# Layer norms of a two-layer decoder: epsilon and the power -1/2 on GpSimd in place of a Newton chain on VectorE

## Chip, cores and metric

One core of a Trainium2 chip runs the whole kernel. Times are device microseconds of that core, the median of several runs. Engines are TensorE (PE; its weight loads are shown as PEld), VectorE (DVE), ScalarE (ACT), GpSimd (POOL) and SyncE (SP, which issues the transfers).

## The reference

The input x holds 32 sequences of 128 tokens by 128 features, with a context of 77 tokens each. Six sublayers follow each other, and a layer norm without learned weights stands behind each:

```
def _layernorm(x, axis=-1, eps=1e-05):
    m = jnp.mean(x, axis=axis, keepdims=True)
    v = jnp.var(x, axis=axis, keepdims=True)
    return (x - m) / jnp.sqrt(v + eps)
...
x = _layernorm(x + _L0_attn_ref(...))    # norm 1: causal attention, 16 heads
x = _layernorm(x + _L0_xattn_ref(...))   # norm 2: attention to the context
x = _layernorm(x + _L0_ffn_ref(...))     # norm 3: 8 experts, the best 2 weighted
x = _layernorm(x + _L1_attn_ref(...))    # norm 4: linear attention
x = _layernorm(x + _L1_xattn_ref(...))   # norm 5: sampled attention to the context
x = _layernorm(x + _L1_ffn_ref(...))     # norm 6: squared relu, five spiking steps
```

## The kernel before

Tokens of a sequence lie on the 128 partitions. The sequences are worked in eight groups of B = 4, so a norm covers 128 partitions by 4 sequences by 128 features, and its variances are a tile of 128 x 4 numbers. The work of a group is cut into two halves: the first (`first` on every engine) holds the two attentions and the experts with norms 1, 2 and 3; the second (`second`) holds the rest with norms 4, 5 and 6. The first half of group g+1 runs interleaved with the second half of group g. The program is therefore: the first half of group 0 alone, a loop of seven passes with both halves, and the second half of group 7 alone.

The order in which the steps of the two halves alternate is written out by hand in `schedule()` and is the same for all engines; each engine works its queue strictly in that order, and semaphores (`Signal`) join them. The step ("a1", i) is step i of the first attention, ("a2", i) of the second, ("m", i) of the experts; LAST is the last step of an attention. `after` says which steps of the second half follow which of the first. Those that matter here:

```
("a1", 8): ["norm4"], ("a1", 10): ["norm4b"], ("a1", 11): ["xT4"], ...
("a2", LAST): [("head", 15)], "xT2": [("head", 16)], ...
("m", 4): ["y5", "norm5"], ("m", 5): ["norm5b"], ("m", 6): ["xT5"], ... ("m", 13): ["out"],
```

A norm has three parts on VectorE. `moments` takes the statistics (L940, L944). `normalize` adds epsilon (L950), makes minus half of it (L951), seeds 1/sqrt from the bits (L952) and does three Newton steps of three instructions each (L955 to L957), all on 128 x 4 numbers; `link` makes each wait for the one before. Then four instructions (L960) scale the four sequences. For norms 4 and 5 `moments` and `normalize` are separate steps (norm4 and norm4b, norm5 and norm5b), for the others they follow each other directly. After a norm TensorE transposes the result (L453, steps xT1 to xT5), and ScalarE copies the transposes out of PSUM; norm 6 is stored instead.

GpSimd's queue holds, for each attention step i: the masked keys of step i + 2 (`mask_keys`, L843), then in the first attention the subtraction of the row maximum of chunk i - 1 (L870), at steps 9 and 13 the values (L833). In the second half it does the residual sums (L822) and the sums of weighted samples (L890, steps "head"). VectorE works in the same steps: L975 (bias) and L978 (row maximum) in the first attention, L1183 the weighting of samples, L1083 the sum over experts.

Of the kernel before, what the change touches and what calls it, by code (L numbers as in the profile page):

```python
# [9 lines left out]
I32 = mybir.dt.int32  # L10
# [4 lines left out]
P = 128  # L15
# [5 lines left out]
B = 4  # L21
# [12 lines left out]
SEED = 1597463007.0  # L34
NEWTON = 3
# [3 lines left out]
CHAIN = (91, 113)  # L39
# [137 lines left out]
def decoder(nc, a, out):  # L177
    NB = a["x"].shape[0]
    G = NB // B
    with ExitStack() as ctx:  # L180
# [135 lines left out]
        hvar = sb("hvar", [P, B])  # L316
        rs = sb("rs", [P, 2, B])
        nt = sb("nt", [P, 2, B])
# [59 lines left out]
        ln2_ready = signal("layer_norm2_ready", 3)  # L378
        gate_shifted = signal("gates_shifted", 1)
# [13 lines left out]
        NZ = 10  # L393
# [403 lines left out]
        def _(pool):  # L797
# [17 lines left out]
            pool.memset(mx[:, :, :], 0.0).then_inc(zeroed, 1)  # L815
            pool.wait_ge(w_loaded, 16 * NLOAD[0])
# [8 lines left out]
            def values(g, s, b):  # L825
# [9 lines left out]
                m.then_inc(vm_ready.sem, 1)  # L835

# [10 lines left out]
            def first(g, step):  # L847
# [15 lines left out]
                elif step[0] in ("a1", "a2"):  # L863
# [9 lines left out]
                    if i in (9, 13):  # L873
                        b = (i - 1) // 4
                        pool.wait_ge(wr(("PV", s, b - 2)), product_done(g, ("PV", s, b - 2)))
                        values(g, s, b)

            def second(g, step):
                if step == "xT3":
# [18 lines left out]
        def _(dve):  # L898
# [38 lines left out]
            def moments(g, src):  # L937
# [7 lines left out]
                link(g, m)  # L945

            def normalize(g, src, dst, ready):


                link(g, dve.tensor_scalar(vare[:, :], mv[:, :, 1], EPS, None, ALU.add))  # L950
                dve.tensor_scalar(hvar[:, :], vare[:, :], -0.5, None, ALU.mult)  # L951
                link(g, dve.tensor_scalar(rs[:, 0, :].bitcast(I32), vare[:, :].bitcast(I32), -0.5, SEED,  # L952
                                          ALU.mult, ALU.add))
                for n in range(NEWTON):
                    link(g, dve.tensor_tensor(nt[:, 0, :], rs[:, n % 2, :], rs[:, n % 2, :], ALU.mult))  # L955
                    link(g, dve.tensor_tensor(nt[:, 1, :], nt[:, 0, :], hvar[:, :], ALU.mult))  # L956
                    link(g, dve.scalar_tensor_tensor(out=rs[:, (n + 1) % 2, :], in0=nt[:, 1, :], scalar=1.5,  # L957
                                                     in1=rs[:, n % 2, :], op0=ALU.add, op1=ALU.mult))
                for b in range(B):
                    m = dve.tensor_scalar(dst[:, b, :], src[:, b, :], mv[:, b, 0:1], rs[:, NEWTON % 2, b:b + 1],  # L960
# [3 lines left out]
            def attention(g, s, i):  # L964
# [36 lines left out]
                if i == LAST:  # L1001
# [5 lines left out]
                    moments(g, ys)  # L1007
                    normalize(g, ys, xs, ln_ready)
# [369 lines left out]
```

## Time and profile before

| | |
|---|---|
| runs before | median 2114.15 us of 3 (2110.02 to 2116.19) |
| profiled execution, first to last instruction (span) | 2111.3 us |
| profiled execution, time beyond its span | not listed |
| TensorE matmul busy | 1788.0 us, 85% |
| VectorE busy | 1474.8 us, 70% |
| ScalarE busy | 1008.4 us, 48% |
| GpSimd busy | 574.8 us, 27% |

A row of a timeline gives the start in us from the first instruction, the busy time, the engine, the line of the kernel, the operation, what it writes and reads with sizes, and how many instructions were merged; the bracket gives the idle time of that engine just before and what ended it. Waits are attributed by semaphore events.

### The profile page before, as it was taken

How to read it: one execution, taken by the hardware profiler on the slowest of the kernel's cores; microseconds unless marked ns; L12 is line 12 of the kernel's file. 1: busy time of each engine (PE TensorE's matmuls, PEld its weight loads, DVE VectorE, ACT ScalarE, POOL GpSimd, SP SyncE). 2: the span in 40 equal slices, each digit the busy share in tenths (PEclk: the TensorE clock that was granted, in tenths of full speed). 3: DMA queues.
4: the chain of work that ended last, by engine and by line, in shares of the span. 5: the costliest groups of instructions: out<-in, count | busy, mean ns of one | idle time of the engine just before them, and what ended most of it. 6: DMA issues, size and time to landing. Idle time of an engine off the chain costs nothing. (4 is left out here: it accounts for less than half of the span.)

```text
span 2111.3 us, 46167 instructions
## 1 busy us (share of the span) xinstructions
PE 1788.0 (85%) x16160; PEld 1325.9 (63%) x16160; DVE 1474.8 (70%) x3791; ACT 1008.4 (48%) x1911; POOL 574.8 (27%) x817
## 2 busy tenths in 40 slices
PE   7889789987989879898898978898798987988593
PEld 4656667665766667666575666766576756766352
DVE  4545857678677777669676696767777786766565
ACT  4433466435663456524564346634475345642261
POOL 7203432033410633006220243204341062300020
PEclk9889989999999989999899999999899998999655
DMA  6000000000000000000000000000000000000000
GB/s 200 1 1 1 1 2 2 1 15 1 2 2 1 15 1 2 2 15 1 2 2 1 15 1 2 2 1 15 1 3 2 6 11 2 2 2 6 1 2 5
DMA packets 14696, 18.43 MB, mean 9 GB/s; under 512 B 1001, under 2 KB 11657, under 8 KB 14057
## 3 DMA queue, kind: packets, MB, share of 16 engines
q1 hardware_dynamic: 14440, 15.14, 2.4%
q8 instruction: 147, 2.41, 0.5%
q14 instruction: 109, 0.88, 0.1%
HBM read 13.04 MB, written 2.10 MB: 7 GB/s over the span
## 5 line engine op out<-in xcount | busy, mean ns | idle before, releaser
L780 ACT ACTIVATE hit<-ps,keys 96x512 bf16<-96x512 f32 x536 | 344.6, 680 | 117.5 <-PE ps L448 107.1
L843 POOL TENSOR_TENSOR KM<-kT,early 128x512 f32<-128x512 f32 (+1 forms) x256 | 222.9, 881 | 602.3 <-ACT kT L728 579.7
L448 PEld LDWEIGHTS ps<-tab,hit 96*128 96x128 bf16 x7680 | 298.3, 101 | 93.8 <-issue 35.6
L448 PE MATMUL ps<-uT,pick 96*96 96x512 f16 x640 | 289.7, 455 | 34.3 <-ACT hit L780 24.9
L890 POOL TENSOR_TENSOR scratch<-scratch 128x160 f32<-128x160 f32 x256 | 142.9, 559 | 637.8 <-DVE scratch L1183 637.8
L448 PE MATMUL ps<-pt,VM 96*128 96x128 f32 (+1 forms) x2048 | 289.2, 289 | 9.7 <-ACT pv L717 7.7
L448 PE MATMUL ps<-tab,hit 96*128 96x32 bf16 x7680 | 296.4, 180 | 0.0
L448 PEld LDWEIGHTS ps<-pt,VM 96*128 96x128 f32 (+1 forms) x2048 | 265.6, 203 | 16.6 <-ACT pv L717 12.6
L448 PE MATMUL ps<-xT,w_fc 128*128 128x512 f32 x512 | 241.4, 610 | 25.6 <-ACT hT L752 25.6
L752 ACT ACTIVATE hT<-ps 128x512 f32<-128x512 f32 x256 | 151.2, 597 | 233.2 <-PE ps L448 233.0
L448 PE MATMUL ps<-KM,qT 128*128 128x308 f32 (+1 forms) x512 | 232.2, 544 | 34.5 <-DVE Pq L982 10.9
L448 PEld LDWEIGHTS ps<-w_proj,hT 128*128 128x128 f32 x2048 | 235.9, 192 | 16.3 <-issue 16.3
L1183 DVE TENSOR_TENSOR scratch<-ps,w 128x320 f32<-128x320 f32 x256 | 124.5, 489 | 173.3 <-PE ps L448 173.1
L448 PE MATMUL ps<-w_proj,hT 128*128 128x128 f32 x2048 | 237.8, 275 | 0.0
L701 ACT ACTIVATE Pq<-Pq 128x512 f32<-128x512 f32 (+1 forms) x256 | 139.4, 545 | 180.7 <-POOL Pq L870 160.3
L492 PEld LDWEIGHTS ps<-early,Pq 128*77 128x77 f32 (+1 forms) x1024 | 125.4, 147 | 137.5 <-ACT pt L690 50.6
L492 PE MATMUL ps<-early,Pq 128*77 128x128 f32 (+1 forms) x1024 | 164.1, 284 | 52.9 <-ACT pt L690 39.9
L690 ACT COPY pt<-ps 128x512 f32<-128x512 f32 (+1 forms) x256 | 148.3, 579 | 113.0 <-PE ps L492 110.5
L448 PEld LDWEIGHTS ps<-xT,w_fc 128*128 128x128 f32 x512 | 86.7, 193 | 141.6 <-ACT hT L752 101.9
L870 POOL TENSOR_TENSOR Pq<-Pq,mx 128x512 f32<-128x512 f32 x128 | 138.9, 1085 | 133.4 <-DVE mx L978 133.2
L1083 DVE SCALAR_TENSOR_TENSOR xb<-ps,gw,xb 128x128 f32<-128x128 f32 x224 | 63.1, 344 | 91.1 <-PE ps L448 89.7
L448 PEld LDWEIGHTS ps<-KM,qT 128*128 128x128 f32 x512 | 81.8, 195 | 71.1 <-issue 24.7
(164 smaller groups left out, 2376.7 us busy)
## 6 DMA issues: line engine op xcount, KB each, us to landing
xin<-in_x_dram SPq DMA_DIRECT2D x8, 256.0 KB, 3.7
w_fc<-in_L_ffn_fc_w_dram SPq DMA_DIRECT2D x1, 2048.0 KB, 24.9
out_dram<-xs SPq DMA_DIRECT2D x16, 128.0 KB, 2.5
late<-in_late_dram SPq DMA_DIRECT2D x1, 1453.0 KB, 12.8
ctxin<-in_ctx_dram SPq DMA_DIRECT2D x8, 154.0 KB
hT<-in_mask_BxS_if_dram SPq DMA_DIRECT2D x1, 1232.0 KB, 13.2
bias<-in_c_bias_dram SPq DMA_DIRECT2D x1, 1024.0 KB, 9.7
pick<-in_c_pick_dram SPq DMA_DIRECT2D x1, 720.0 KB, 20.3
```

Of the source, the lines that this page charges most:

```text
L448: return pe.matmul(o, lhsT, rhs, start=start, stop=stop)
L492: m = pe.transpose(ap(("PT", s, k))[0:nk, n * P:(n + 1) * P], Pq[:, k % 4, n, 0:nk], ident[:, :])
L690: act.copy(dst, ap(name) if src is None else src).then_inc(em(name), 1)
L701: act.activation(Pq[:, k % 4, :, 0:nk], Pq[:, k % 4, :, 0:nk], ACT.Exp).then_inc(probs.sem, 1)
L752: act.activation(hT[:, e % 2, c, :], ap(name), ACT.Gelu).then_inc(em(name), 1)
L780: act.activation(hit[:, j % NHIT, :], ap(("hit", j))[0:NKP, :], ACT.Relu, bias=hitbias[:, :]).then_inc(em(("hit", j)), 1)
L843: pool.tensor_tensor(KM[:, i % 4, :, 0:nk], spread_rows(kT[:, b * nk:(b + 1) * nk], HC), headmask[:, c * HC:(c + 1) * HC].unsqueeze(2).bro ...
L870: pool.tensor_tensor(Pq[:, k % 4, :, :], Pq[:, k % 4, :, :], mx[:, k % 4, :].unsqueeze(2).broadcast_to([P, HC, P]), ALU.subtract)\
L890: pool.tensor_tensor(kvs[:, h % HH, 2 * p:2 * p + 2, :, :].rearrange("q b n e -> q (b n) e"), gwt[:, k % 4, :, :, 0, :].rearrange("q b n e ...
L1083: m = dve.scalar_tensor_tensor(out=ys[:, b, :], in0=ap(name)[:, b * P:(b + 1) * P], scalar=gw[:, b, e:e + 1], in1=(ys if e else xs)[:, b, ...
L1183: dve.tensor_tensor(gwt[:, k % 4, :, :, :, :].rearrange("q t n s e -> q t (n s) e"), src, bc(w, 2 * E), ALU.mult).then_inc(em(name), 1)
```

## The change

The mean and variance stay on VectorE. `moments` now signals GpSimd. GpSimd adds epsilon from a constant tile, waits for its own addition, and raises the sum to the power -0.5, again with a constant tile as exponent; `normalize` on VectorE waits for that and only scales. On GpSimd the pair stands, for norms 1 and 2, at the end of the attention's last step; for norm 3 at "end"; for norms 4, 5 and 6 at the steps norm4b, norm5b and out. Two memsets for the constant tile come at the start.

```
-CHAIN = (91, 113)
+CHAIN = (55, 77)
...
-        hvar = sb("hvar", [P, B])
-        rs = sb("rs", [P, 2, B])
-        nt = sb("nt", [P, 2, B])
+        rs = sb("rs", [P, B])
+        power = sb("power", [P, 2, B])
...
+            pool.memset(power[:, 0, :], -0.5).then_inc(zeroed, 1)
+            pool.memset(power[:, 1, :], EPS).then_inc(zeroed, 1)
+            pool.wait_ge(zeroed, NZ)
...
+            def inverse_deviation(g, var, done, n):
+                pool.wait_ge(var.sem, var.at(g, n))
+                pool.tensor_tensor(vare[:, :], mv[:, :, 1], power[:, 1, :], ALU.add).then_inc(done.sem, 1)
+                pool.wait_ge(done.sem, done.at(g, 2 * n - 1))
+                pool.tensor_tensor(rs[:, :], vare[:, :], power[:, 0, :], ALU.pow).then_inc(done.sem, 1)
...
+                    if i == LAST:
+                        inverse_deviation(g, var_ready, rs_ready, s)
+                elif step == "end":
+                    inverse_deviation(g, var_ready, rs_ready, 3)
...
+                if step in ("norm4b", "norm5b", "out"):
+                    inverse_deviation(g, var2_ready, rs2_ready, {"norm4b": 1, "norm5b": 2, "out": 3}[step])
...
             def moments(...):
                 ...
-                link(g, m)
+                m.then_inc(done.sem, 1)
...
             def normalize(...):
-                link(g, dve.tensor_scalar(vare[:, :], mv[:, :, 1], EPS, None, ALU.add))
-                dve.tensor_scalar(hvar[:, :], vare[:, :], -0.5, None, ALU.mult)
-                link(g, dve.tensor_scalar(rs[:, 0, :].bitcast(I32), vare[:, :].bitcast(I32), -0.5, SEED,
-                                          ALU.mult, ALU.add))
-                for n in range(NEWTON):
-                    link(g, dve.tensor_tensor(nt[:, 0, :], rs[:, n % 2, :], rs[:, n % 2, :], ALU.mult))
-                    link(g, dve.tensor_tensor(nt[:, 1, :], nt[:, 0, :], hvar[:, :], ALU.mult))
-                    link(g, dve.scalar_tensor_tensor(out=rs[:, (n + 1) % 2, :], in0=nt[:, 1, :], scalar=1.5,
-                                                     in1=rs[:, n % 2, :], op0=ALU.add, op1=ALU.mult))
+                dve.wait_ge(scaled.sem, scaled.at(g, 2 * n))
                 for b in range(B):
```

## Rows read from the trace of the kernel before

**Rows 1.** The page: busy us (share of the span) xinstructions.

```profile
PE 1788.0 (85%) x16160; PEld 1325.9 (63%) x16160; DVE 1474.8 (70%) x3791; ACT 1008.4 (48%) x1911; POOL 574.8 (27%) x817
```

**Rows 2.** Waits: engine, tile, line <- waited for: total us, times, longest.

```profile
PE ps L453 <- DVE xs L960: 46.4, 27, 6.1
```

**Rows 3.** Timeline around norm 2, second loop pass.

```profile
609.71 0.28 DVE L944 BATCH_NORM_AGGREGATE mv<-stats 128x2 f32<-128x6 f32 x3
...
612.27 1.11 DVE L960 TENSOR_SCALAR xs<-xb,mv,rs 128x128 f32<-128x128 f32 x4
...
613.51 1.11 PE L453 MATMUL ps<-early,xs 128*128 128x128 f32 x4 [1.21 <-DVE xs L960]
```

**Rows 4.** Timeline around norm 4, second loop pass.

```profile
481.75 1.04 POOL L870 TENSOR_TENSOR Pq<-Pq,mx 128x512 f32<-128x512 f32 x1
481.83 0.99 DVE L951 TENSOR_SCALAR hvar<-vare 128x4 f32<-128x4 f32 x1
...
482.75 1.04 POOL L843 TENSOR_TENSOR KM<-kT,early 128x512 f32<-128x512 f32 x1
482.82 0.63 ACT L701 ACTIVATE Pq<-Pq 128x512 f32<-128x512 f32 x1 [1.48 <-POOL Pq L870]
...
485.42 1.12 DVE L960 TENSOR_SCALAR xs<-xb,mv,rs 128x128 f32<-128x128 f32 x4
...
486.59 0.66 PE L453 MATMUL ps<-early,xs 128*128 128x128 f32 x4 [1.38 <-DVE xs L960]
...
487.93 1.04 POOL L870 TENSOR_TENSOR Pq<-Pq,mx 128x512 f32<-128x512 f32 x1 [4.14 <-DVE mx L978]
```

**Rows 5.** Timeline around norm 5, second loop pass.

```profile
640.32 0.28 DVE L944 BATCH_NORM_AGGREGATE mv<-stats 128x2 f32<-128x6 f32 x3
...
646.60 0.65 PE L453 MATMUL ps<-early,xs 128*128 128x128 f32 x4 [0.17 <-DVE xs L960]
```

**Rows 6.** Timeline around norm 1 of the first group.

```profile
67.39 0.28 DVE L944 BATCH_NORM_AGGREGATE mv<-stats 128x2 f32<-128x6 f32 x3
...
71.13 1.12 DVE L960 TENSOR_SCALAR xs<-xb,mv,rs 128x128 f32<-128x128 f32 x4
...
72.30 1.11 PE L453 MATMUL ps<-early,xs 128*128 128x128 f32 x4 [3.67 <-DVE xs L960]
```

**Rows 7.** Timeline behind norm 4 of the last group.

```profile
1969.44 1.11 PE L453 MATMUL ps<-early,xs 128*128 128x128 f32 x4 [5.51 <-DVE xs L960]
```

**Rows 8.** Timeline around norm 3 of the first group.

```profile
191.48 0.28 DVE L944 BATCH_NORM_AGGREGATE mv<-stats 128x2 f32<-128x6 f32 x3
...
195.92 1.11 DVE L960 TENSOR_SCALAR xs<-xb,mv,rs 128x128 f32<-128x128 f32 x4
...
197.11 1.10 POOL L822 TENSOR_TENSOR xb<-xin,rows 128x512 f32<-128x512 f32 x1 [1.64 <-DVE xs L960]
197.17 0.65 PE L453 MATMUL ps<-early,xs 128*128 128x128 f32 x4 [0.83 <-DVE xs L960]
```

**Rows 9.** GpSimd's groups by line and shape: xcount | busy us, mean ns | idle.

```profile
L870 POOL TENSOR_TENSOR Pq<-Pq,mx 128x512 f32<-128x512 f32 x128 | 138.9, 1085 | 133.4 <-DVE mx L978 133.2
...
L833 POOL TENSOR_TENSOR VM<-hT,rows 128x64 f32<-128x64 f32 x64 | 17.8, 302 | 4.4 <-ACT hT L690 4.4
...
L806 POOL MEMSET VM<- 128x4096 f32 x1 | 3.5, 3511 | 1.2 <-issue 1.2
...
L815 POOL MEMSET mx<- 128x16 f32 x1 | 0.1, 121 | 0.0
```

**Rows 10.** Timeline: VectorE's next work after norms 1, 6 and 3 in the loop.

```profile
525.85 0.49 DVE L1183 TENSOR_TENSOR scratch<-ps,w 128x320 f32<-128x320 f32 x1 [1.14 <-PE ps L448]
...
688.00 1.13 DVE L1083 SCALAR_TENSOR_TENSOR xb<-ps,gw,xb 128x128 f32<-128x128 f32 x4 [1.37 <-PE ps L448]
...
700.42 0.69 DVE L975 TENSOR_TENSOR Pq<-ps,bias 128x512 f32<-128x512 f32 x1 [2.82 <-PE ps L448]
```

**Rows 11.** Busy time by engine in stretches: PE, PEld, DVE, ACT, POOL, then granted clock.

```profile
609.00:613.00 4.00, 3.30 (x56) 2.09 (x52) 3.54 (x23) 3.24 (x5) 0.07 (x1) 0.50 0.02 6
```

More of the change, by code:

```diff
@@ L33 @@
 EPS = 1e-5
-SEED = 1597463007.0
-NEWTON = 3
 VN = 3
@@ L378, in decoder @@
         ln2_ready = signal("layer_norm2_ready", 3)
+        var_ready = signal("variance_ready", 3)
+        var2_ready = signal("variance2_ready", 3)
+        rs_ready = signal("inverse_deviation_ready", 6)
+        rs2_ready = signal("inverse_deviation2_ready", 6)
         gate_shifted = signal("gates_shifted", 1)
@@ L392, in decoder @@
         NLOAD = [0, 0]
-        NZ = 10
+        NZ = 12
         NPREP = 7
@@ L876, in first @@
                         values(g, s, b)
+                    if i == LAST:
+                        inverse_deviation(g, var_ready, rs_ready, s)
+                elif step == "end":
+                    inverse_deviation(g, var_ready, rs_ready, 3)
             def second(g, step):
-                if step == "xT3":
+                if step in ("norm4b", "norm5b", "out"):
+                    inverse_deviation(g, var2_ready, rs2_ready, {"norm4b": 1, "norm5b": 2, "out": 3}[step])
+                elif step == "xT3":
                     pool.wait_ge(ln_ready.sem, ln_ready.at(g, 3))
@@ L935, in per_batch, with moments @@
                 return t.unsqueeze(1).broadcast_to([t.shape[0], n, *t.shape[1:]])
-            def moments(g, src):
+            def moments(g, src, done, n):
                 for b in range(B):
@@ L944, in moments, with normalize @@
                     m = dve.bn_aggr(mv[:, b, :], stats[:, b, :])
[L945 to L958 removed]
+                m.then_inc(done.sem, 1)
+            def normalize(g, src, dst, ready, scaled, n):
+                dve.wait_ge(scaled.sem, scaled.at(g, 2 * n))
                 for b in range(B):
[L960 removed]
+                    m = dve.tensor_scalar(dst[:, b, :], src[:, b, :], mv[:, b, 0:1], rs[:, b:b + 1],
                                           ALU.subtract, ALU.mult)
@@ L1006, in attention @@
                     dve.wait_ge(em(("y", s, B - 1)), product_read(g, ("y", s, B - 1)))
-                    moments(g, ys)
-                    normalize(g, ys, xs, ln_ready)
+                    moments(g, ys, var_ready, s)
+                    normalize(g, ys, xs, ln_ready, rs_ready, s)
             def gates(g):
@@ L1089, in first @@
                     dve.wait_ge(stored.sem, stored.at(g, 0))
-                    moments(g, ys)
-                    normalize(g, ys, xs2, ln_ready)
+                    moments(g, ys, var_ready, 3)
+                    normalize(g, ys, xs2, ln_ready, rs_ready, 3)
                     assert links["x"] == CHAIN[0], links
@@ L1256, in second @@
                     residual(g, "y4", 1)
-                    moments(g, ys2)
+                    moments(g, ys2, var2_ready, 1)
                 elif step in ("norm4b", "norm5b"):
-                    normalize(g, ys2, xs2, ln2_ready)
+                    normalize(g, ys2, xs2, ln2_ready, rs2_ready, int(step[4]) - 3)
                 elif step == "scale5":
@@ L1286, in second @@
                     residual(g, "y5", 2)
-                    moments(g, ys2)
+                    moments(g, ys2, var2_ready, 2)
                 elif step == "square":
@@ L1294, in second @@
                 elif step == "out":
-                    moments(g, ys2)
-                    normalize(g, ys2, xs2, ln2_ready)
+                    moments(g, ys2, var2_ready, 3)
+                    normalize(g, ys2, xs2, ln2_ready, rs2_ready, 3)
                     assert links["y"] == CHAIN[1], links
```

## The prediction, written before the changed kernel was run

> **What bounds the kernel now.** I read the page's busy shares first: TensorE is busy 85% of the 2111.3 us span, VectorE 70%, GpSimd 27% [rows 1]. So TensorE's queue is nearly the clock of this kernel, and an edit on VectorE or GpSimd pays only where TensorE stands still for it. The view of waits prices exactly that: TensorE's transposes of a normalized tensor (L453) waited 46.4 us for L960, the last step of a norm, in 27 waits [rows 2]. There are 48 norms (six in each of eight groups), so 21 are hidden already. Then the timeline around each kind of norm shows how much of each wait is the Newton chain. I name the norms 1 to 6 by their order in the model: 1 and 2 after the two attentions of the first half, 3 its "end", 4, 5 and 6 (norm4b, norm5b, out) in the second half.
>
> The reader should see four patterns. Norm 2 in the loop: statistics end at 609.99, the twelve steps of the chain fill the time to the scaling at 612.27, and TensorE waits 1.21 us for the result [rows 3]. Norm 4 in the loop: its chain shares the time with GpSimd's work for the attention. L951, one of the twelve, takes 0.99 us beside GpSimd's L870, where the average step at norm 2 takes 2.28/12 = 0.19, the scaling starts at 485.42 and TensorE waits 1.38 us [rows 4]. Norm 5: only 0.17 us of waiting [rows 5]. And the places without a partner half, before the loop and behind it, where TensorE waits 3.67 us [rows 6] or 5.51 us [rows 7].
>
> **The change, part by part.** Each norm loses twelve VectorE instructions between the statistics and L960: 2.28 us from the end of the statistics (609.71 + 0.28) to 612.27 [rows 3]. In their place stand a hand-over to GpSimd, an addition of 4 columns, a wait for it, a power of 4 columns, and a hand-over back. Hand-overs: GpSimd's L822 starts 0.08 us after L960 ends (195.92 + 1.11) [rows 8]; ScalarE's L701 starts 0.03 us after GpSimd's L870 (481.75 + 1.04) [rows 4]. I take 0.08 and 0.04, and 0.05 for GpSimd's wait on itself. The addition lies between a GpSimd memset of 16 columns, 0.12 us, and its two-input operation on 64 columns, 0.30 us [rows 9]; I take 0.20. Together about 0.4 us (0.3 where the hand-over to GpSimd is already past).
>
> The power appears nowhere in the trace. From below it can't beat the 0.12 us memset. From above I take GpSimd's longest instruction, the 3.51 us memset [rows 9]; a software routine could exceed even that. Four columns are little work, but a power is a logarithm, a product and an exponential. A two-input step on 64 columns takes 0.30 and on 512 columns 1.09 us [rows 9]; a power of 4 columns is, I judge, equivalent to a few hundred columns of simple steps, so I take the middle of those two, P = 0.7 us. The new stretch is then 1.1 us against 2.28: 1.18 saved where nothing else interferes.
>
> The Trainium skill (GPSIMD Engine Reference, section "Elementwise — side-by-side cycle accounting") puts GpSimd at about half VectorE's speed on a two-input operation. The 1.09 us of L870 for 512 columns is in line with that. By that ratio the addition would take about 0.38 us (an estimate from the page and the 0.19 us of an average VectorE step), and the sum would shrink by 13 x 0.18 = 2.3 us.
>
> Now by place, with P = 0.7:
> - Norm 2, seven loop passes: GpSimd is idle there, so min(1.18, TensorE's wait of 1.21) = 1.18 each [rows 3]; 8.3 us.
> - Norm 4, seven passes: GpSimd's queue holds the shift L870 of the same attention step ahead of the new pair, and it ends at 482.79. L843, the next key mask, now stands behind the pair. So L960 can start at 482.79 + 0.3 + 0.7 = 483.8 instead of 485.42, 1.6 earlier; TensorE can take 1.38 of it [rows 4]; 9.7 us. VectorE comes free 1.6 earlier too. The delayed L843 is covered: GpSimd idles 4.14 us before its next L870 [rows 4].
> - Norm 5, seven passes: statistics end at 640.60 and GpSimd is idle, so the result is ready before VectorE comes for it; TensorE gains its whole 0.17 [rows 5]; 1.2 us.
> - Exposed norms: norm 2 of the first group, norm 3 of the last loop pass, norms 4, 5 and 6 of the last group (the last one sets the end itself). Waits of the kind of [rows 7], longer than the saving: 5 x 1.18 = 5.9 us.
> - Norm 1 of the first group: 67.67 to 71.13 is 3.46, because GpSimd's masks run beside it. Now they run behind: 3.46 - 1.1 = 2.4 us, within TensorE's 3.67 [rows 6].
> - Norm 3 of the first group: 191.76 to 195.92. The shortening is 3.1, but GpSimd's L822 reaches its turn 1.64 earlier at most (its idle time) [rows 8]; I count 1.5 us.
> - Nothing: norm 1 in the loop (VectorE idles 1.14 us before L1183 anyway), norm 6 (1.37 before L1083), norm 3 (2.82 before L975) [rows 10]. If the new stretch grew past 2.28 us plus those covers, these 20 places would start to pay. Two more memsets on GpSimd and its wait at the start cost 0.12 us each [rows 9], under the weights' loading; uncovered they would cost 0.3 us once.
>
> Sum: 8.3 + 9.7 + 1.2 + 5.9 + 2.4 + 1.5 = 29.0 us off the span of 2111.3. The profile gives no time for that execution beyond its span; the runs' median, 2114.15, lies 2.85 above it, which I leave as it is. 2114.15 - 29.0 = 2085.
>
> How the sum depends on P: each 0.1 us costs 1.3 us (13 places) up to P = 0.93, where norm 4 uses up its 1.38 and joins; from there 2.0 us (20 places). At 0.93 the sum is 26.0, so it reaches zero at P = 0.93 + 26.0/20 = 2.2 us. At 0.12 it is about 33, the time 2081. At 3.5: 1.3 x 20 = 26 us lost, some 1 from norm 3 of the first group and some 5 where the covers of [rows 10] run out, so 2146.
>
> What would come late next? At norm 2, TensorE's transposes are followed by products that wait for nothing of VectorE's; at norm 4 both TensorE and VectorE move forward together, and GpSimd and ScalarE wait for these two. So I count the gains as kept.
>
> **Rivals.**
> 1. The power is slow, and the kernel is slower. Place: the 13 waits of norm 2 and the exposed norms, and norm 4. For it: a function GpSimd has not run here, done in software for 128 partitions; nothing in the profile caps it. Against it: only 4 columns, when 512 columns of a simple operation take 1.09 us. It decides from P = 2.2; at 3.5 the time is 2146, beyond that more than 20 us more per 1 us.
> 2. The power is middling, P between 1.2 and 2.2: gains of 21 to 0, time 2094 to 2114. At 1.7, 2104.
> 3. The gaps close but the time comes back in the loop. Norms 2 and 4 in the loop hold 18 of the 29 us, and TensorE there also waits for ScalarE and for VectorE's other work. If half comes back the time is 2094, if all, 2103. For it: 70% of VectorE's time is filled, and norm 4 lies in a stretch where three engines alternate. Against it: the waits after norm 4 (GpSimd's 4.14 us) all trace back to L960.
> 4. A first use of the power costs a load once, at 67.7 us, on an exposed norm. Nothing in the trace shows one; bounded by GpSimd's longest instruction it is 0 to 3.5 us, so up to 2089. The Trainium skill (GPSIMD Engine Reference, section "Instruction dispatch") states some 6 us for the first call of a freshly loaded kernel; by that the time would be 2091. It changes the size, not the sign.
> 5. Upside: TensorE's granted clock is 0.50 (its 1.2 GHz level) from 609 to 613 around norm 2 [rows 11], after waits of that stretch. If shorter waits let it rise sooner, the 3.3 us busy there could fall towards half, 1 us or so in each of seven passes: down to 2078.
>
> **How the numbers follow.** Forecast, with rivals 4 and 5 as its edges (2078 to 2096): 0.58. Rival 2: 0.12. Rival 3: 0.12. Rival 1: 0.18. A measurement of this kernel tells apart about 0.3%, 6.3 us, so "faster" means under 2107.8. Rival 2 gives two thirds of its chance to faster, one third to no change; rival 3 nearly all to faster; of rival 1 a little (P just above 2.2) is no change. Faster 0.76, same 0.07, slower 0.17. The range: the lower end is the lower bound of P with part of rival 5, 2077; the upper end must cover rivals 2 and 3 and the near part of rival 1 (P about 2.6, 20 x 0.4 = 8 us lost): 2122. Left out are some 0.04 below and 0.14 above. The forecast's own range is 2078 to 2096.
>
> **What would show each step.** In the changed profile: the duration of the GpSimd power (0.7 expected, 2.2 decides); 1.1 us from the statistics' end to L960's successor at norm 2; TensorE's waits for normalized tensors fallen from 46.4 us to about 20; at norm 4 the pair right behind L870 and the 0.99 us stretches gone; VectorE's busy time down by its 576 chain instructions. I am wrong if the power is long, if GpSimd reaches the pair late (a wait ahead of it in its queue), or if the waits vanish and others grow by as much.

## The result, and the profile after

The changed kernel takes 2094.45 us (median of 4 runs, 2091.82 to 2096.47), the kernel before beside it 2114.77 us (2110.02 to 2116.19). The ratio is 0.9913, 95% interval 0.9891 to 0.9936: 20.3 us faster, or 13.5 to 23.1 us by the interval, where 29.0 were forecast. Measured again on another occasion it gave 2094.57 us and a ratio of 0.9923 (0.9900 to 0.9946).

The busy shares of the page after (busy us, share of the span of 2094.7 us, instructions) answer to [rows 1]:

```profile
PE 1795.9 (86%) x16160; PEld 1328.7 (63%) x16160; DVE 1376.4 (66%) x3215; ACT 1009.0 (48%) x1911; POOL 632.7 (30%) x915
```

VectorE lost 576 instructions and 98.4 us of busy time, GpSimd gained 57.9 us. TensorE, with the same 16160 matmuls, is busy 7.9 us longer than before. That is the first sign that something besides the norms has changed: TensorE's granted clock, as the table below shows.

The view of waits after (engine, tile, line <- waited for: total us, times, longest) answers to [rows 2]:

```profile
DVE xs L967 <- POOL rs L845: 64.7, 41, 2.4
...
PE ps L454 <- DVE xs L967: 30.1, 19, 5.2
```

TensorE's wait for normalized tensors fell from 46.4 to 30.1 us, and from 27 waits to 19. A new wait stands ahead of it: VectorE now waits for GpSimd's result at L967 in 41 norms.

GpSimd's two new groups after (by line and shape: xcount | busy us, mean ns | idle ahead of them), and then the power by its source line (shortest/median/longest ns, first and last start):

```profile
L845 POOL TENSOR_TENSOR rs<-vare,power 128x4 f32<-128x4 f32 x48 | 48.7, 1014 | 3.8
...
L843 POOL TENSOR_TENSOR vare<-mv,power 128x4 f32<-128x4 f32 x48 | 9.7, 201 | 787.1 <-DVE mv L960 787.1
```

```profile
L845 POOL TENSOR_TENSOR rs<-vare,power x48: 1006/1017/1027, 66.0 to 2089.8; 128x4 f32<-128x4 f32 x48
```

The power, P in the prediction, takes 1.02 us in each of 48 places, the first one too. The addition takes 0.20, as taken from [rows 9].

Norm 2 after, second loop pass (start us, duration us, instruction, [idle before it <- what ended the wait]), answers to [rows 3]:

```profile
604.17 0.28 DVE L960 BATCH_NORM_AGGREGATE mv<-stats 128x2 f32<-128x6 f32 x3
...
604.53 0.20 POOL L843 TENSOR_TENSOR vare<-mv,power 128x4 f32<-128x4 f32 x1 [0.99 <-DVE mv L960]
...
604.81 1.02 POOL L845 TENSOR_TENSOR rs<-vare,power 128x4 f32<-128x4 f32 x1
...
605.87 1.12 DVE L967 TENSOR_SCALAR xs<-xb,mv,rs 128x128 f32<-128x128 f32 x4 [1.41 <-POOL rs L845]
...
607.11 1.11 PE L454 MATMUL ps<-early,xs 128*128 128x128 f32 x4 [0.34 <-DVE xs L967]
```

From the end of the statistics (604.17 + 0.28) to the scaling at 605.87 it is 1.41 us, against 2.28 in [rows 3]: 0.08 to GpSimd, 0.20, 0.08 of GpSimd waiting for itself, 1.02, and 0.04 back. TensorE's wait fell by the same 0.87, from 1.21 to 0.34.

Norm 4 after, second pass, answers to [rows 4]:

```profile
473.46 1.04 POOL L880 TENSOR_TENSOR Pq<-Pq,mx 128x512 f32<-128x512 f32 x1
474.46 0.20 POOL L843 TENSOR_TENSOR vare<-mv,power 128x4 f32<-128x4 f32 x1
...
474.74 1.02 POOL L845 TENSOR_TENSOR rs<-vare,power 128x4 f32<-128x4 f32 x1
...
475.73 1.04 POOL L853 TENSOR_TENSOR KM<-kT,early 128x512 f32<-128x512 f32 x1
...
475.80 1.83 DVE L967 TENSOR_SCALAR xs<-xb,mv,rs 128x128 f32<-128x128 f32 x4 [2.41 <-POOL rs L845]
...
477.68 0.66 PE L454 MATMUL ps<-early,xs 128*128 128x128 f32 x4 [0.76 <-DVE xs L967]
```

The pair stands right behind the shift L880, as forecast. But the key mask L853, which ran beside the Newton chain before, now runs beside the scaling, and the scaling takes 1.83 us instead of 1.12. It is not slowed evenly: of its four instructions (L967) the first takes 1.06 us and ends 0.08 us behind the mask, the other three take 0.33 us each, as they do with no neighbour (each of the four starts before the one ahead of it has ended, so 1.11 us in all). The first one is held until the mask is done.

Norm 1 of the first group after answers to [rows 6]; it shows the same: a scaling of 1.93 us where it was 1.12 (masks beside it).

```profile
66.05 1.02 POOL L845 TENSOR_TENSOR rs<-vare,power 128x4 f32<-128x4 f32 x1
...
67.04 1.36 POOL L853 TENSOR_TENSOR KM<-kT,early 128x308 f32<-128x308 f32 x2
...
67.11 1.93 DVE L967 TENSOR_SCALAR xs<-xb,mv,rs 128x128 f32<-128x128 f32 x4 [1.42 <-POOL rs L845]
...
69.09 0.76 PE L454 MATMUL ps<-early,xs 128*128 128x128 f32 x4 [3.66 <-DVE xs L967]
```

Norm 3 of the first group after answers to [rows 8]: two masks and then four short operations on the values run from the scaling's start, and the scaling takes 2.57 us.

```profile
189.31 2.04 POOL L853 TENSOR_TENSOR KM<-kT,early 128x512 f32<-128x512 f32 x2
...
189.37 2.57 DVE L967 TENSOR_SCALAR xs<-xb,mv,rs 128x128 f32<-128x128 f32 x4 [1.40 <-POOL rs L845]
...
192.44 0.60 PE L454 MATMUL ps<-early,xs 128*128 128x128 f32 x4
```

**Where the 16.6 us of the two profiled spans went.** I cut both executions at the ends of the 48 norms' statistics. Each way holds the same work in every pass, so the ways can be compared one by one. Beside each stands how much of it TensorE spent at a granted clock of 0.50 (its 1.2 GHz level), us:

| way | passes | before, us (at 0.50) | after, us (at 0.50) | change |
|---|---|---|---|---|
| start to norm 1 | 1 | 67.7 (2.7) | 65.7 (0) | -2.0 |
| first group, norm 1 to norm 4 | 1 | 154.3 (24.6) | 151.5 (20.5) | -2.8 |
| norm 4 to norm 1 | 7 | 309.4 (71.7) | 302.5 (71.7) | -6.9 |
| norm 1 to norm 2 | 7 | 630.6 (48.7) | 634.0 (56.3) | +3.4 |
| norm 2 to norm 5 | 7 | 214.4 (57.2) | 208.4 (56.4) | -6.0 |
| norm 5 to norm 6 | 7 | 298.4 (0) | 295.7 (0) | -2.7 |
| norm 6 to norm 3 | 7 | 76.8 (0.5) | 76.8 (0.3) | 0.0 |
| norm 3 to norm 4 | 6 | 191.4 (13.1) | 195.3 (30.6) | +3.9 |
| last group, norm 3 to norm 6, and the rest | 1 | 168.2 (141.7) | 164.7 (144.3) | -3.5 |

The first line is not the change's doing: a second profiled execution of the kernel before reached norm 1 at 65.65 us, with nothing at the lower clock. The other falls make 21.9 us. Two ways grew, by 7.3 us together, and these are the two in which TensorE spent clearly more time at the lower clock (7.6 and 17.5 us). (The runs' medians differ by 20.3 us where this pair of profiled executions differs by 16.6; experiment 9 shows how far executions of the same code lie apart.) In the way from norm 3 to norm 4 it shows pass by pass. The stretch view of the kernel before (window; length, then busy us of PE, PEld, DVE, ACT, POOL, then granted clock):

```profile
694.20:725.34 31.14, 27.10 (x142) 18.48 (x140) 25.06 (x53) 15.25 (x31) 23.31 (x26) 1.00 0.01 2
445.01:477.55 32.54, 28.98 (x142) 19.67 (x142) 25.07 (x54) 15.25 (x31) 23.21 (x26) 0.95 0.01 2
```

And of the changed kernel:

```profile
687.45:721.07 33.62, 30.11 (x142) 20.22 (x142) 23.18 (x42) 15.25 (x31) 24.41 (x28) 0.90 0.01 2
438.14:469.50 31.36, 28.09 (x138) 18.89 (x138) 23.19 (x42) 15.04 (x31) 24.42 (x28) 0.95 0.01 1
```

At the same mean clock of 0.95 the changed kernel is 1.2 us shorter here (31.36 against 32.54). But another of its passes has 0.90 where one of the kernel before had 1.00, and there it is 2.5 us longer. In the order of the six passes the way holds 3, 0, 6, 3, 0 and 0 us at the lower clock before, and 3, 7, 3, 7, 7 and 3 after.

### The profile page after: what moved, and what is told of

Same layout as the page of the kernel before. It is cut to its first block and busy times, and to the rows that moved or that the text cites. A ratio compares the mean times of both kernels' runs of the same rounds, so it can differ in the third digit from the quotient of the medians.

```text
span 2094.7 us, 45283 instructions
## 1 busy us (share of the span) xinstructions
PE 1795.9 (86%) x16160; PEld 1328.7 (63%) x16160; DVE 1376.4 (66%) x3215; ACT 1009.0 (48%) x1911; POOL 632.7 (30%) x915
## 5 line engine op out<-in xcount | busy, mean ns | idle before, releaser
L843 POOL TENSOR_TENSOR vare<-mv,power 128x4 f32<-128x4 f32 x48 | 9.7, 201 | 787.1 <-DVE mv L960 787.1
L853 POOL TENSOR_TENSOR KM<-kT,early 128x512 f32<-128x512 f32 (+1 forms) x256 | 222.6, 879 | 31.5 <-ACT kT L729 20.9
L880 POOL TENSOR_TENSOR Pq<-Pq,mx 128x512 f32<-128x512 f32 x128 | 138.9, 1086 | 118.2 <-DVE mx L985 118.0
## 6 DMA issues: line engine op xcount, KB each, us to landing
w_fc<-in_L_ffn_fc_w_dram SPq DMA_DIRECT2D x1, 2048.0 KB, 23.1
```

What stands on the lines that cost most here:

```text
L843: pool.tensor_tensor(vare[:, :], mv[:, :, 1], power[:, 1, :], ALU.add).then_inc(done.sem, 1)
L853: pool.tensor_tensor(KM[:, i % 4, :, 0:nk], spread_rows(kT[:, b * nk:(b + 1) * nk], HC), headmask[:, c * HC:(c + 1) * HC].unsqueeze(2).bro ...
L880: pool.tensor_tensor(Pq[:, k % 4, :, :], Pq[:, k % 4, :, :], mx[:, k % 4, :].unsqueeze(2).broadcast_to([P, HC, P]), ALU.subtract)\
```

## The experiments

Each kernel is the changed one with one edit. Ratios are against the kernel before, with 95% intervals; "over the changed kernel" is against its 2094.45 us. My theory was that the new stretch (1.41 us) on the path explains the size, place by place. The rivals were a cost that goes on beyond the path (GpSimd's occupation as such), the scaling slowed by the key mask, and TensorE's clock.

**1. The power as a multiplication.** Same instruction, place and hand-overs, another operation. This kernel leaves out the inverse root, so its results are not the reference's; it prices the time of the power:

```diff
-                pool.tensor_tensor(rs[:, :], vare[:, :], power[:, 0, :], ALU.pow).then_inc(done.sem, 1)
+                pool.tensor_tensor(rs[:, :], vare[:, :], power[:, 0, :], ALU.mult).then_inc(done.sem, 1)
```

> GpSimd multiplies by -0.5 where the changed kernel raises to the power -0.5; queue, waits and sizes are the same, the normalized values are not the reference's. Theory A (the power's 1.02 us lies on the path where TensorE waits for a norm): the instruction falls to about 0.2 us. TensorE can take its remaining waits of 0.34 at norm 2 and 0.76 at norm 4 in seven passes (2.4 and 5.3 us), 0.8 at five exposed norms (4.1) and at the first group's (0.8): 12 to 13 us below the changed kernel's 2094.5, so near 2082. Rival B (the gains come from the work taken off VectorE and the power hardly matters): within 4 us of 2094.5. Rival C (TensorE has no other limit there and each of the 20 places gives its full 0.82): 16 us or more, 2078 or less.

Measured: 2066.22 us (2063.66 to 2068.19), ratio 0.9787 (0.9746 to 0.9827), 28.2 us under the changed kernel. Its timeline at norm 2:

```profile
589.55 0.20 POOL L845 TENSOR_TENSOR rs<-vare,power 128x4 f32<-128x4 f32 x1
...
589.78 1.11 DVE L967 TENSOR_SCALAR xs<-xb,mv,rs 128x128 f32<-128x128 f32 x4 [0.60 <-POOL rs L845]
```

The stretch is 0.60 us and TensorE waits no longer at norm 2. Here at most 0.34 us of waiting was left to save, yet the way from norm 2 to norm 5 shortened by 1.37 us a pass (198.8 against 208.4 in all), and its time at the lower clock fell from 8 to under 5 us a pass. In sum 324 us of this execution ran at the lower clock, against 380 in the changed kernel's. So the path alone (12 to 13 us, theory A) does not explain it. By its number the result belongs to rival C, but not by its mechanism: C has at most 0.82 us at each place, and norm 2 gave 1.37. Path and clock together come near the number (see experiment 9).

**2. The power twice.** The first result goes to a tile that nobody reads:

```diff
+                pool.tensor_tensor(spare[:, :], vare[:, :], power[:, 0, :], ALU.pow)
                 pool.tensor_tensor(rs[:, :], vare[:, :], power[:, 0, :], ALU.pow).then_inc(done.sem, 1)
```

> The power is computed twice, the first time into a spare tile, so the stretch between statistics and scaling grows from 1.41 to about 2.45 us. Theory A: 20 places pay about 1.02 us each (norm 2 and norm 4 in seven passes, five exposed norms, one in the first group), norms 1, 5, 6 and 3 in the loop stay covered: 20 us above 2094.5, about 2115, no gain left over the kernel before. This is the sum's break-even price of 2.2 us put to the test. Rival B: under 8 us above, near 2100.

Measured: 2124.91 us (2119.93 to 2126.10), ratio 1.0063 (1.0041 to 1.0084), 30.5 us over the changed kernel and slower than the kernel before. Timeline at norm 2, and at norm 4:

```profile
608.75 1.02 POOL L846 TENSOR_TENSOR spare<-vare,power 128x4 f32<-128x4 f32 x1
...
609.75 1.01 POOL L847 TENSOR_TENSOR rs<-vare,power 128x4 f32<-128x4 f32 x1
...
610.79 1.11 DVE L969 TENSOR_SCALAR xs<-xb,mv,rs 128x128 f32<-128x128 f32 x4 [2.39 <-POOL rs L847]
...
612.03 1.11 PE L455 MATMUL ps<-early,xs 128*128 128x128 f32 x4 [1.38 <-DVE xs L969]
```

```profile
480.53 1.82 DVE L969 TENSOR_SCALAR xs<-xb,mv,rs 128x128 f32<-128x128 f32 x4 [3.40 <-POOL rs L847]
...
482.41 0.66 PE L455 MATMUL ps<-early,xs 128*128 128x128 f32 x4 [1.74 <-DVE xs L969]
```

The stretch is 2.39 us and TensorE waits 1.38 and 1.74 us where it waited 1.21 and 1.38 in [rows 3, 4]: at P = 2.0 both kinds of norm are already worse than before. The way from norm 2 to norm 5 grew by 0.99 us a pass, as the path says. The way from norm 4 to norm 1 grew by 2.7 us a pass, with 17 us of each pass at the lower clock where the changed kernel has 10 on average: 1.0 for the path, and the rest goes with the clock. Theory A had 20 us over the changed kernel; 30.5 came.

**3. The twice-taken power in the covered norms alone** (norms 1, 3, 5 and 6; not 2 and 4):

```diff
+                if twice:
+                    pool.tensor_tensor(spare[:, :], vare[:, :], power[:, 0, :], ALU.pow)
```

> The power computed twice at norms 1, 3, 5 and 6 only, once at norms 2 and 4. Theory A (these are covered in the loop): only five of the 34 places pay, two in the first group and norm 3 of the last pass, norms 5 and 6 of the last group, 1.0 us each: 5 us above the changed kernel, ratio to before about 0.994. Rival F (doubling everywhere cost 32 us, not 20, because the covered places pay as well): 12 us or more above the changed kernel, ratio 0.997 or more.

Measured: 2103.52 us (2098.82 to 2105.60), ratio 0.9958 (0.9938 to 0.9978), 9.1 us over the changed kernel. In its trace the ways from norm 5 to norm 6 and from norm 6 to norm 3 are unchanged (295.6 and 76.8 us), so the cover there holds a second power. What grew: the first group by 1.7 us and the last group by 3.9 (the exposed norms among these; 5 us were expected of them), and the ways out of and into norm 4 by 2.1 and 3.7 us, both with more time at the lower clock (88.7 against 71.7, and 37.5 against 30.6 us). The way from norm 1 to norm 2 was 8.0 us shorter in this execution, with 33.6 us at the lower clock for 56.3. So occupying GpSimd costs nothing where VectorE and TensorE have other work; the 9.1 us, between the 5 of theory A and the 12 of rival F, are made up of exposed norms and clock, and one profiled execution can't divide them further.

**4. The key mask held back** until the scaling of norm 4 is done:

```diff
                     inverse_deviation(g, var2_ready, rs2_ready, {"norm4b": 1, "norm5b": 2, "out": 3}[step])
+                    if step == "norm4b":
+                        pool.wait_ge(ln2_ready.sem, ln2_ready.at(g, 1))
```

> After the power of norm 4 GpSimd waits for VectorE's scaling to end before it goes on to the next key mask. Theory D (the mask's reads and writes beside VectorE's scaling stretch the scaling from 1.12 to 1.83 us, 0.7 us in each of seven passes): the scaling takes 1.12 again, the transposes' wait falls from 0.76 to near 0, the time falls by 5 us to about 2089.5. Rival: the mask is late and the attention steps behind it wait for it; then no gain or up to 8 us loss.

Measured: 2087.94 us (2085.96 to 2095.13), ratio 0.9896 (0.9862 to 0.9929). Its timeline at norm 4:

```profile
471.14 1.11 DVE L969 TENSOR_SCALAR xs<-xb,mv,rs 128x128 f32<-128x128 f32 x4 [2.41 <-POOL rs L845]
471.21 1.06 PE L449 MATMUL ps<-pt,VM 128*128 128x128 f32 x8
...
472.31 0.66 PE L454 MATMUL ps<-early,xs 128*128 128x128 f32 x4
472.41 1.04 POOL L853 TENSOR_TENSOR KM<-kT,early 128x512 f32<-128x512 f32 x1 [1.31 <-DVE xs L969]
```

The scaling is back at 1.11 us and TensorE goes from the matmuls before (471.21 + 1.06) to the transposes in 0.04 us. From the statistics to the transposes it is 7.47 us in every pass, against 8.18. That settles the cause of the 1.83: the key mask beside the scaling. The Trainium skill (SBUF — State Buffer, section "Who interferes with whom") says that a scaling of this kind can take the pair of memory ports that VectorE shares with GpSimd, and that whoever comes first holds the pair for its whole instruction; the trace agrees with that: 1.83 us with the mask beside it and 1.11 without, and the difference lies in one instruction that ends 0.08 us behind the mask.

Repeated on another occasion:

> The kernel with the hold behind norm 4 once more, beside the kernel before on this call's chip, to see whether its 2087.9 us stands off the changed kernel's 2094.5. Theory D (0.7 us in each of seven passes): ratio 0.989 to 0.991, scaling 1.12 us in every pass. Rival (the first figure was drawn low by the clock): ratio 0.992 or more.

Measured: 2087.16 us (2081.92 to 2090.03), ratio 0.9878 (0.9849 to 0.9907). This is the fastest of the kernels that leave nothing out, about 7 us under the changed one in the medians. Its two intervals overlap the changed kernel's, and its twelve runs had 363 us at the lower clock on average where the ten of the changed kernel had 376, which alone is worth some 3 to 5 us. So the size of the gain is open; the 0.7 us by which scaling and transposes come earlier in each pass is certain.

**5. The pair two attention steps earlier**, ahead of other GpSimd work of norm 4:

```diff
-                if step in ("norm4b", "norm5b", "out"):
-                    inverse_deviation(g, var2_ready, rs2_ready, {"norm4b": 1, "norm5b": 2, "out": 3}[step])
+                if step in ("norm4", "norm5b", "out"):
+                    inverse_deviation(g, var2_ready, rs2_ready, {"norm4": 1, "norm5b": 2, "out": 3}[step])
```

> GpSimd's pair for norm 4 stands at the step norm4, two attention steps earlier, so that the result lies ready when VectorE comes to scale. Theory A: VectorE scales 2.4 us earlier in each pass, TensorE's 0.76 us goes, and the row work behind it moves up by 1 us or so: 5 to 9 us below 2094.5, near 2087. Rival: GpSimd waits at norm4 for the statistics with its masks and shifts queued behind, and loses there (the pair's 1.3 us per pass on a GpSimd that has no slack in these steps): no gain, or up to 9 us slower.

Measured: 2098.63 us (2086.63 to 2108.95), ratio 0.9930 (0.9898 to 0.9962): no gain over the changed kernel, as the rival said, where theory A had 2087. Its timeline at norm 4:

```profile
465.11 0.28 DVE L960 BATCH_NORM_AGGREGATE mv<-stats 128x2 f32<-128x6 f32 x3
...
465.75 1.02 POOL L845 TENSOR_TENSOR rs<-vare,power 128x4 f32<-128x4 f32 x1
...
469.17 3.32 DVE L967 TENSOR_SCALAR xs<-xb,mv,rs 128x128 f32<-128x128 f32 x4
...
472.77 1.06 PE L449 MATMUL ps<-pt,VM 128*128 128x128 f32 x8
473.67 0.60 PE L454 MATMUL ps<-early,xs 128*128 128x128 f32 x4
```

The power is done 2.4 us before VectorE comes for it, but the scaling now lies beside three GpSimd operations of over 1 us and takes 3.32 us: three of its four instructions take 1.07 us, one for each of these, and one takes 0.34. TensorE's transposes stand 8.28 us behind the statistics (473.67 - 465.39; in two of the seven passes 9.3 and 9.5); in the changed kernel it is 8.18. The scaling is done at 472.49 and TensorE still has the matmuls of 472.77 ahead of the transposes, so here the norm no longer sets their start.

**6. Earlier and held back**, both edits (4 and 5) together:

> The pair for norm 4 at the step norm4, and at norm4b GpSimd waits for the end of VectorE's scaling before the next mask. In the kernel with the early pair alone the scaling took 3.3 us because three GpSimd operations ran beside it; in the one with the hold alone it took 1.12 but began 2.5 us later. Theory D (only neighbours on GpSimd stretch the scaling): it is stretched by one shift at most, ends 6.0 us or less after the statistics against 7.40 with the hold alone, and the pass gains up to 1 us over the hold: ratio 0.986 to 0.990. Rival: TensorE is the limit from there, since it reaches the transposes no sooner: no gain over the hold, ratio 0.990.

Measured: 2090.95 us (2082.42 to 2093.25), ratio 0.9902 (0.9876 to 0.9927). Still a scaling of 2.58 us (the mask ahead of it in the queue and a shift lie beside it, where one shift was expected), and transposes 8.28 us behind the statistics:

```profile
469.09 2.58 DVE L969 TENSOR_SCALAR xs<-xb,mv,rs 128x128 f32<-128x128 f32 x4
```

Nothing is gained over holding the mask alone. Of the two places that were tried for the pair, the one right behind the shift is at least as good.

**7. Norm 4 alone back on VectorE with its Newton chain**, the five other norms as changed:

```diff
-                    normalize(g, ys2, xs2, ln2_ready, rs2_ready, int(step[4]) - 3)
+                    if step == "norm4b":
+                        normalize_newton(g, ys2, xs2, ln2_ready)
+                    else:
+                        normalize(g, ys2, xs2, ln2_ready, rs2_ready, 1)
```

> Norm 4 by the Newton chain on VectorE as before, the five others with the power on GpSimd. Theory A: each pass gives back what the change gained at norm 4, the way from statistics to transposes 9.04 instead of 8.18 us, and the exposed norm 4 of the last group gives back 0.87: 7 us above the changed kernel, ratio about 0.9945. Rival: norm 4 gains nothing, as VectorE waits 2.4 us for GpSimd there and the scaling then takes 1.83 us: no difference to the changed kernel, or faster.

Measured: 2120.78 us (2113.77 to 2131.76), ratio 1.0066 (1.0041 to 1.0090): 26.3 us over the changed kernel, where 7 were due by the path. Its profiled execution, the fastest of its seven, took 2112.0 us, 17.3 over the changed kernel's: 5.6 in the ways from norm 4 to norm 1, 2.6 in the last group, and 9.7 in the ways from norm 1 to norm 2, which hold no edit at all (643.7 against 634.0 us), but 87.3 us at the lower clock against 56.3. This miss brought the clock to the fore.

**8. Half the change**: norms 1 to 3 on GpSimd, norms 4 to 6 with the Newton chain.

```diff
-                if step in ("norm4b", "norm5b", "out"):
-                    inverse_deviation(g, var2_ready, rs2_ready, {"norm4b": 1, "norm5b": 2, "out": 3}[step])
-                elif step == "xT3":
+                if step == "xT3":
```

> Norms 1, 2 and 3 with the power on GpSimd, norms 4, 5 and 6 by the Newton chain. Theory A by places: the gains of norm 2 in seven passes (6.1 us), of norms 1, 2 and 3 of the first group (some 3) and of norm 3 of the last pass (0.9) stay, those of norms 4 (6), 5 (2.7) and of the last group (2.6) go: 10 us below the kernel before, 11 above the changed one, ratio 0.995. Rival G (seen in the kernel with norm 4 alone on Newton, 2120.8: a mixture meets the lower clock more often than either pure kernel): at or above the kernel before, ratio 1.000 to 1.007.

Measured: 2128.61 us (2113.78 to 2137.17), ratio 1.0065 (1.0037 to 1.0094). Half the change, with the whole gain at norm 2 (208.5 us from norm 2 to norm 5, as in the changed kernel), is slower than no change, as rival G said. Against the kernel before, the time is in ways where the path gives nothing: 644.2 us from norm 1 to norm 2 with 83.3 at the lower clock, and 200.8 from norm 3 to norm 4 with 39.5 (630.6 with 48.7 and 191.4 with 13.1 before); in all 422 us at the lower clock against 360 before. Why a mixture meets the lower clock more often stays open.

**9. The changed kernel and the kernel before, once more**, to see what of this is the code and what the execution.

> The changed kernel unchanged, on the chip of the other runs of this call, for a closer ratio and a second trace. Theory E (beside its own instructions, the span depends on how long TensorE's clock is granted at half, 382 us in the first trace of this kernel and 362 in that of before, in stretches that differ from pass to pass): the second trace has the same 1.41 us stretches and the same passes where the clock is the same, but a sum at half clock that differs by up to 30 us and a span that differs with it by about a third of that, up to 10 us. Rival: the spans and clocks repeat within 3 us, and the differences between the kernels are in their code.

> The kernel before, unchanged, for a second trace and as a null comparison. Theory E (the same code shows another sum at half clock in another execution): the steps between norms take the same times at the same clock, but the sum at half clock, 362.4 us in the first trace, differs by 10 us or more, and the span by 3 us or more; the ratio is 1 within its interval. Of special interest is the way from norm 3 to norm 4, at half clock for 13 us in the first trace of before and for 30 to 37 us in all traces of the changed kernels but the one with the multiplication: if it is again near 13 us, the change itself calls up the lower clock there; if near 30, the first trace was a lucky one.

Measured: the changed kernel 2094.57 us (2091.35 to 2099.44), ratio 0.9923; the kernel before 2111.48 us (2099.81 to 2119.05), ratio to itself 1.0001 (0.9968 to 1.0033). The mean clock of the four profiled executions, in the view of the cores; the kernel before, its second execution, the changed kernel, its second execution:

```profile
core 0: 2111.3 us, clock 0.915
```

```profile
core 0: 2105.3 us, clock 0.919
```

```profile
core 0: 2094.7 us, clock 0.909
```

```profile
core 0: 2097.6 us, clock 0.906
```

The kernel before spent 360 and 340 us at the lower clock, the changed one 380 and 396 (counted to the last instruction; the 362 and 382 of the expectations run 2 us past it). The way from norm 3 to norm 4 repeats for the kernel before (191.4 and 192.8 us, with 13.1 and 13.7 at the lower clock) and for the changed one (195.3 and 198.1, with 30.6 and 37.5), and the eight executions of the other kernels with a power on GpSimd have 27 to 40 us there, the one with the multiplication 13.7. That extra goes with the code. The way from norm 1 to norm 2 doesn't repeat in this way: 48.7 and 55.7 us at the lower clock before, 56.3 and 55.0 after; this part belongs to the execution. The way from norm 4 to norm 1 doesn't either: 309.4 and 302.7 us before (71.7 and 47.8 at the lower clock), 302.5 and 304.9 after (71.7 and 85.3). So this second pair of executions lies only 7.7 us apart, and the -6.9 of the table for this way is partly luck of the pair. The distances on the path do repeat: from the statistics to the transposes of norm 4 it is 9.04 us in all 14 passes before and 8.18 in all 14 after.

The clock's part can be separated with the runs, as each has its span and mean clock on record (time at the lower clock = 2 x (1 - clock) x span). Over the 76 such runs of the kernel before, from three occasions, that time lies between 323 and 405 us, 362 on average, and a straight line through them gives 0.36 us of time for each us of it (plus or minus 0.05). The ten runs of the changed kernel have 376 us on average; the line puts the kernel before at 2117.2 us there, and the changed kernel's mean of 2094.5 lies 22.7 us lower (plus or minus 2.5). This is an estimate; by the slope within the changed kernel's own ten runs, 0.23, it would be 21. The same reckoning for the others, time at the lower clock and distance from that line: multiplication 323 and -32, twice 419 and -8, covered norms twice 394 and -21, norm 4 by Newton 425 and -12.5, half the change 416 and -4. So of the 28 us that the multiplication gained over the changed kernel about 19 go with the clock and 9 or 10 with the path, and of the 30 us that the doubled power lost about 15 go with each. Half the change still keeps less than the 10 us that its places promised, and why is not known.

## Why the prediction was right or wrong

The direction, the places and the order of size were right; 29.0 us were forecast, 20.3 came. Two steps failed, the price of the power and the cover of the delayed key mask at norm 4, and a term that the sum put at nothing, TensorE's clock, took back some 3 to 5 us. By the prediction's own steps:

**The hand-overs and P.** P was put at 0.7 us and is 1.02; GpSimd's wait for itself is 0.08, not 0.05. The new stretch is 1.41 us, not 1.1, so a place saves 0.87 instead of 1.18. This is the mis-sized term that costs most: 13 places by 0.31 are 4 us. The prediction's bounds (0.12 to 3.5) held it; its choice of a middle between the operations of 64 and 512 columns was too low. That the row of 512 columns, 1.09 us, is nearly the price is luck and no rule: a multiplication of the power's own shape takes 0.20. The sum that the prediction drew up for other P would have said 24 us at P = 1.02.

**Norm 2:** 6.1 us for 8.3, all of it by the 0.87. TensorE took the whole saving in every pass and it was kept up to norm 5 (6.0 us in each of the two pairs of executions).

**Norm 4:** 6.0 us for 9.7. The start of the scaling moved as forecast, 6.29 us behind the statistics instead of 7.87, 1.6 earlier. What failed is the step that called the delayed key mask covered. I asked only who waits for the mask and not what it runs beside: it took 0.7 us back from each scaling. Nor was TensorE's wait of 1.38 the bound of the gain: with the mask held back its transposes come 1.57 us earlier than before. From the statistics to the transposes it is 8.18 us against 9.04, 0.86 a pass. Experiment 4 undoes just this.

**Norm 5:** 2.7 us for 1.2, the whole way to norm 6 (42.62 to 42.24 us a pass, in each of seven). I had counted TensorE's wait of 0.17 [rows 5], and it was worth 0.33. The matmuls ahead of the transposes start 4.80 us behind the statistics in both kernels (before first, then after), and the transposes follow them by 1.20 us before and by 0.87 after:

```profile
645.40 1.03 PE L448 MATMUL ps<-late,cT 128*96 128x256 f32 x4
```

```profile
639.03 1.03 PE L449 MATMUL ps<-late,cT 128*96 128x256 f32 x4
...
639.90 0.60 PE L454 MATMUL ps<-early,xs 128*128 128x128 f32 x4
```

In the second the transposes start before the profile has the matmuls end (639.03 + 1.03), so an idle time counted from that end is too small a price for the wait.

**Exposed norms:** 0.87 each, 4.4 us for 5.9. **Norm 1 of the first group:** 1.2 us for 2.4, **norm 3 of the first group:** 0.9 for 1.5; in both the masks now lie beside the scaling (1.93 and 2.57 us for 1.12 and 1.11), the same failed step as at norm 4.

**The sum** by these places is 6.1 + 6.0 + 2.7 + 4.4 + 1.2 + 0.9 = 21.3 us. The ways of the table that shrank make 21.9, and the runs at an equal time at the lower clock 21 to 23 (experiment 9).

**"I count the gains as kept"** failed in part. Rival 3, that time comes back in the loop, came true in small, by a mechanism that the prediction had not named for it: TensorE's granted clock. Rival 5 had looked at the clock for an upside, at norm 2; there it stayed as it was (57.2 and 56.4 us), and it fell where nothing of the change lies on the path. The price can be read from passes of the same kernel with the same work: from norm 1 to norm 2 the changed kernel takes 88.75 us with 2 us at the lower clock and 94.24 us with 19, 0.32 us for each. In the profiled pair the two ways with more of it took back 7.3 us, which leaves 16.6 with the 2.0 of the start; in the other pair they took back 4.6, and the way from norm 4 to norm 1, with 37.5 us more of it, another 2.2. In the runs the changed kernel has 14 us more of it than the kernel before, which takes back 3 to 5 us of the 21 to 23.

**Rivals 1 and 2:** neither came. The point from which a slow power makes the kernel slower lies nearer than the 2.2 us of the prediction: at 2.0 the kernel is slower (experiment 2). At norm 2 the stretch is then 2.39 against 2.28, at norm 4 the slowed scaling is added, and the clock comes on top. The prediction had given norm 4 neither of the last two. **Rival 4**, a load on the first use: the first power took 1.02 us like the others and started 0.08 us behind its addition, again like the others. The Trainium skill's figure for a first call of a freshly loaded kernel (GPSIMD Engine Reference, section "Instruction dispatch"), some 6 us, did not show here.

**The waits** for normalized tensors fell to 30.1 us, not to about 20: 0.31 us too little at 13 places is 4 of it, the scaling beside the masks 0.7 in each of seven passes is 5 more.

**What stays open** is why TensorE's clock falls in one arrangement and not in another. At the end of a pass both kernels show the same picture, TensorE idle for about 2.5 us and then its transposes of the input. The rows are from the second pass, and under each pair stands the stretch around its second row, in the form of the stretch views above (the granted clock is the third figure from the end). Before:

```profile
693.99 0.65 PE L453 MATMUL ps<-early,xin 128*128 128x128 f32 x4 [2.45 <-issue]
...
695.39 1.98 PE L448 MATMUL ps<-xT,early 128*128 128x512 f32 x4 [0.75 <-ACT xT L690]
```

```profile
694.00:698.00 4.00, 3.25 (x16) 2.06 (x17) 3.18 (x20) 1.86 (x3) 0.69 (x1) 1.00 0.02 6
```

After:

```profile
687.40 1.11 PE L454 MATMUL ps<-early,xin 128*128 128x128 f32 x4 [2.62 <-issue]
...
689.26 3.78 PE L449 MATMUL ps<-xT,early 128*128 128x512 f32 x4 [0.75 <-ACT xT L691]
```

```profile
688.00:692.00 4.00, 3.25 (x7) 1.30 (x6) 1.11 (x4) 1.22 (x2) 0.81 (x1) 0.50 0.01 2
```

The same four matmuls take 1.98 us in the one and 3.78 in the other. The idle time before differs by 0.17 us, and its length alone does not decide: in the twelve such places of the two executions before it is 2.15 to 3.06 us, and eleven of them have at most 3.4 us at the lower clock behind them; after, the eight with 2.38 to 2.65 us have 6.8 and the four with 1.58 to 2.24 have 3.4. The runs show that it goes with the code here (two executions each) and what it costs, not what decides it. No kernel was run with norm 3 alone changed, the norm that lies next to this place. Nor did I find why, at an equal clock of 0.95, the way from norm 3 to norm 4 is 1.2 us shorter; the prediction gave it nothing.

## What to carry to other kernels

Of an operation that a change pushes back in an engine's queue two things must be asked: who waits for it, and what does it now run beside. When a chain of small steps moves to another engine, an operation that no row shows needs wide bounds, and neither its number of columns nor a row of another operation prices it: power and multiplication of one shape lie a factor of five apart here. And before a change of 1% is explained by its place, cut the traces into ways of equal work and compare the granted clock of each: a stretch that the edit never touched can hold as much of the difference. With the clock of every run on record, a line through many runs of one kernel tells how much of a difference is clock.

## What the runs showed of the hardware

- A power on GpSimd over 128x4 values takes 1.02 us, a multiplication or addition of the same shape 0.20 us (experiment 1); the first power costs no more than the 47 others. The hand-overs by semaphore around it: 0.08 us from VectorE to GpSimd, 0.08 from GpSimd to itself, 0.04 back.
- VectorE's four scalings of 128x128 take 1.11 us alone, 1.83 beside one GpSimd operation with two inputs of 1.04 us, 2.57 beside two in a row and 3.32 beside three. Each such operation holds one scaling instruction for its whole length (1.06 to 1.08 us instead of 0.33); the 0.99 us of the 4-column L951 beside L870 in [rows 4] is the same thing, as it ends at 482.82, 0.03 us behind L870.
- The same code can run 340 or 360 us at TensorE's lower clock, in executions of 2105.3 and 2111.3 us, and 323 to 405 us over 76 runs, and each us of it goes with 0.36 us of time; the runs of the kernel before lie between 2099.8 and 2119.1 us in one comparison, while those of the changed kernel lie within 5 and 8 us in its two.
- Edits off TensorE move its time at the lower clock, in either direction. Averages of the runs: 362 us before, 376 with the change, 416 with half of it, 419 with the doubled power, 323 with the multiplication, with the same TensorE work in all.
